# The row of maxima: a 32x32 block transpose on VectorE and four copies on ScalarE in place of two matmuls with minus the identity and one copy

## What was changed

VectorE writes the maxima of a unit's two halves into columns 0 and 32 of a zeroed 128x64 tile. After the second half it transposes the tile in blocks of 32x32 into `mturn`; rows 0, 32, 64 and 96 of that then hold 64 maxima each. ScalarE puts these four pieces, negated, into row 96 of `qst`. TensorE's two row matmuls go, and the first scores of a unit no longer wait for the row of the unit before.

```diff
-        mcol = a_sb("mcol", [P, 2, 2], f32r)
-        negid = a_sb("negid", [P, P], f32r)
+        mcol = a_sb("mcol", [P, 2, 2 * DH], f32)
+        mturn = a_sb("mturn", [P, 2, 2 * DH], f32)
...
             def max_scores(n, k, p, head=None):
                 st, q, _ = par_of(k)
-                if p == 0:
-                    wait(pe, s_mrow, n)
-                    if q == 0:
-                        wait(pe, s_stk[st], head)
-                else:
-                    wait(pe, s_red, 2 * n + 1)
+                wait(pe, s_red, 2 * n + p)
+                if p == 0 and q == 0:
+                    wait(pe, s_stk[st], head)
...
-            def max_row(n, k):
-                wait(pe, s_red, 2 * n + 2)
-                for p in range(2):
-                    last = mm(MX[0:1, p * P:(p + 1) * P], mcol[:, k % 2, p:p + 1], negid[:, :], True, True)
-                last.then_inc(s_mt, 1)
...
-                        if p == 0 and not (last and k == 7):
-                            max_row(n + 1, k + 1)
...
             def row_copy(n, k):
                 st, q, _ = par_of(k)
                 wait(act, s_mt, n + 1)
-                copy(qst[st][MROW:MROW + 1, q * QT:(q + 1) * QT], MX[0:1, 0:QT]).then_inc(s_mrow, 1)
+                row = qst[st][MROW:MROW + 1, q * QT:(q + 1) * QT].rearrange("o (p b t) -> o b p t", p=2, t=DH)
+                for b in range(P // DH):
+                    last = copy(row[:, b, :, :], mturn[b * DH:b * DH + 1, k % 2, :].rearrange("o (p t) -> o p t", p=2),
+                                scale=-1.0)
+                last.then_inc(s_mrow, 1)
...
             def take_max(n, k, p):
                 wait(dve, s_mx, 2 * n + p + 1)
-                nc.vector.tensor_reduce(mcol[:, k % 2, p:p + 1], MX[:, :], AX, ALU.max).then_inc(s_red, 1)
+                nc.vector.tensor_reduce(mcol[:, k % 2, p * DH:p * DH + 1], MX[:, :], AX, ALU.max).then_inc(s_red, 1)
+                if p == 1:
+                    wait(dve, s_mrow, n - 1)
+                    wait(dve, s_red, 2 * n + 2)
+                    nc.vector.transpose(mturn[:, k % 2, :], mcol[:, k % 2, :]).then_inc(s_mt, 1)
```

More of the change, by code:

```diff
@@ L253, in build @@
         s_ones = sem("s_ones")
-        s_negid = sem("s_negid")
         s_wload = sem("s_wload")
@@ L1004, in x_transpose @@
                 if j == 0:
-                    wait(pe, s_mrow, B * UNITS)
+                    wait(pe, s_red, 2 * B * UNITS)
                 wait(pe, t_xnl, j)
@@ L1078, in batch @@
                 conv(b, 3, 1)
-                max_row(n, 0)
                 conv(b, 3, 2)
@@ L1100, in _ @@
             pe.wait_ge(s_ones, 2)
-            pe.wait_ge(s_negid, 1)
             prepare(0, 2)
@@ L1217, in _ @@
             act.wait_ge(s_const, 7)
-            copy(negid[:, :], ident[:, :], scale=-1.0).then_inc(s_negid, 1)
             act.wait_ge(s_tri, 1)
@@ L1475, in _ @@
                 nc.vector.memset(f(kst[i][MROW:MROW + 1, :]), 1.0).then_inc(s_ones, 1)
+            nc.vector.memset(mcol[:, :, :], 0.0).then_inc(s_ones, 1)
+            dve.wait_ge(s_ones, 3)
             def weights(gs):
```

## The computation

```python
q = q * cos + rotate_every_two(q) * sin
k = k * cos + rotate_every_two(k) * sin
dots = jnp.einsum('bhid,bhjd->bhij', q, k) * SCALE
attn = jax.nn.softmax(dots, axis=-1)
attn = jnp.einsum('bhij,hg->bgij', attn, mix)
out = jnp.einsum('bhij,bhjd->bhid', attn, v)
```

## Where the time went without the edit

| what | before |
|---|---|
| time, median of 3 runs | 2858.82 us (2858.2 to 2859.89) |
| span of the profiled execution | 2878.6 us |
| TensorE matmul busy | 2768.2 us (96%) |
| VectorE busy | 2278.7 us (79%) |
| ScalarE busy | 1463.3 us (51%) |
| GpSimd busy | 1376.1 us (48%) |
| chain that ended last | TensorE 75%, VectorE 10%, ScalarE 4%, GpSimd 4% |
| row matmuls (MX from negid and mcol) | 512, median 222 ns |
| row copy (qst from MX, 1x256) | 256, median 372 ns |
| granted TensorE clock, 400 to 2400 us | 1.00 |

### Its profile

How to read it: one execution, slowest core, us unless ns; L and a number is a source line. 1 busy time by engine, 2 the same in 40 slices (tenths; PEclk the granted TensorE clock), 3 DMA queues, 4 the chain that set the end, 5 groups by cost and what they waited for, 6 DMA issues and landing times.

```text
span 2878.6 us, 50878 instructions
## 1 busy us (share of the span) xinstructions
PE 2768.2 (96%) x20202; PEld 2594.5 (90%) x20202; DVE 2278.7 (79%) x3471; ACT 1463.3 (51%) x1883; POOL 1376.1 (48%) x1049
## 2 busy tenths in 40 slices
PE   6999999999999999999999999999999999998896
PEld 5899989998999899998999899999999899987675
DVE  6777798778978898878887897888877888776554
ACT  3455445553555355544555355535554455566561
POOL 4344533544345524653354534553465335447663
PEclk9999999999999999999999999999999999999998
DMA  2556030102112111202111210211110201156675
GB/s 112 204 192 223 13 99 23 32 25 96 37 27 70 56 56 45 73 11 98 38 32 54 96 37 27 70 52 57 34 45 11 97 23 32 55 173 219 211 241 210
DMA packets 96338, 238.04 MB, mean 83 GB/s; under 512 B 19704, under 2 KB 24386, under 8 KB 96102
## 3 DMA queue, kind: packets, MB, share of 16 engines
q1 hardware_dynamic: 87014, 217.84, 23.1%
q0 software_dynamic: 9088, 16.94, 1.7%
HBM read 131.23 MB, written 105.30 MB: 82 GB/s over the span
## 4 chain that ended last, share of the span: by engine, by line
PE 75%; DVE 10%; ACT 4%; issue 4%; POOL 4%; another core or an unknown queue 2%; DMA 1%; SPq 0%; POOLq 0%; DVEq 0%; ACTq 0%
PE PV L748 49%; PE ST L748 13%; PE MX L748 12%; ACT h L1215 1%; DVE rt L1569 1%; DVE E L1564 1%; DVE ul L1523 1%; ACT xr L1215 1%; DVE E L1565 1%; POOL acc L635 1%; POOL rt L628 1%; ACT Eh L1215 0%; DVE mcol L1599 0%; DVE E L1541 0%
## 5 line engine op out<-in xcount | busy, mean ns | idle before, releaser
L635 POOL TENSOR_TENSOR acc<-acc,tmp 128x256 f32<-128x256 f32 x512 | 803.9, 1570 | 1202.0 <-DVE tmp L1614 1200.0
L1215 ACT ACTIVATE Eh<-ST 128x1024 fp32r<-128x1024 f32 x512 | 525.2, 1026 | 736.2 <-PE ST L748 736.2
L1599 DVE TENSOR_REDUCE mcol<-MX 128x1 fp32r<-128x1024 f32 x512 | 625.5, 1222 | 241.5 <-PE MX L748 240.8
L748 PE MATMUL PV<-vh,Eh 128*128 128x258 f32 x4096 | 766.5, 289 | 0.0
L748 PE MATMUL PV<-vh,El 128*128 128x258 f32 x4096 | 746.2, 284 | 0.0
L748 PE MATMUL PV<-vl,Eh 128*128 128x256 f32 x4096 | 736.3, 281 | 4.4 <-DVE vl L1594 4.4
L748 PEld LDWEIGHTS PV<-vh,Eh 128*128 128x128 f32 x4096 | 631.6, 190 | 50.8 <-issue 6.7
L1604 DVE TENSOR_TENSOR El<-E,Eh 128x1024 fp32r<-128x1024 f32 x512 | 643.2, 1256 | 0.4
L748 PEld LDWEIGHTS PV<-vl,Eh 128*128 128x128 f32 x4096 | 597.9, 189 | 6.1 <-DVE vl L1594 6.1
L748 PEld LDWEIGHTS PV<-vh,El 128*128 128x128 f32 x4096 | 597.0, 190 | 0.0
L1215 ACT ACTIVATE E<-ST 128x1024 f32<-128x1024 f32 x512 | 521.5, 1019 | 0.0
(11 more groups left out here) (270 smaller groups left out, 3343.4 us busy)
## 6 DMA issues: line engine op xcount, KB each, us to landing
rows<-xr SPq DMA_DIRECT2D x68, 520.0 KB, 6.4
stk<-rt SPq DMA_DIRECT2D x64, 512.0 KB, 2.8
kst<-stk SPq DMA_DIRECT2D x192, 128.0 KB
qst<-stk SPq DMA_DIRECT2D x192, 128.0 KB
wt<-wall SPq DMA_DIRECT2D x39, 514.0 KB
wt<-wall SPq DMA_DIRECT2D x39, 512.5 KB
xrow<-rows SPq DMA_DIRECT2D x39, 260.0 KB
xr<-in_x_dram SPq DMA_DIRECT2D x8, 512.0 KB, 3.3
```

Source lines behind the costliest of these rows:

```text
L635: nc.gpsimd.tensor_tensor(acc[:, ic, :], acc[:, ic, :], tmp[:, p, :], ALU.add).then_inc(s_acc, 1)
L748: return nc.tensor.matmul(o, w, m, start=start, stop=stop)
L1215: return nc.scalar.activation(o, i, func, **kw)
L1599: nc.vector.tensor_reduce(mcol[:, k % 2, p:p + 1], MX[:, :], AX, ALU.max).then_inc(s_red, 1)
```

## On the chip

The edit cost 1.3% of the run time.

| what | before | after |
|---|---|---|
| time, median | 2859.36 us (2858.2 to 2861.04) | 2896.73 us (2893.98 to 2898.42) |
| ratio to before, 95% interval | | 1.0127 (1.0115 to 1.0139) |
| span of the profiled execution | 2878.6 us | 2894.8 us |
| TensorE matmul busy | 2768.2 us (96%) | 2757.7 us (95%) |
| VectorE busy | 2278.7 us | 2316.0 us |

The kernel got slower by 37.4 us, and the attention alone has that: its last unit comes 2549.8 - 2511.9 = 37.9 us later.

What follows compares the result with a forecast made beforehand. TensorE was taken to bound the attention: 0.17 us saved in each of 256 units is 44 us, so 2858.8 becomes 2815; 5 us for late VectorE units gives 2820 us, 8 times in 10 between 2808 and 2845.

Steps and rivals of the forecast that it cites:

- TensorE bounds the attention, and the two row matmuls cost it 0.17 us per unit, 44 us in all.: Attention: TensorE's matmuls run back to back, so dropping two row matmuls saves 0.17 us per unit, 44 us over 256.
- A transpose of 64 columns on VectorE takes 0.3 us at most and goes into idle time.: VectorE after the last reduce: the block transpose adds some 0.3 us at most per 7.7 us unit, filling idle time.
- A copy of 64 takes 0.21 us, so four take 0.84 us and end 0.16 us before the row is needed, earlier if they overlap.: ScalarE after the transpose: copies of about 0.21 us end at 507.08, before the second scores' weight load at 507.24.
- The overlap that the prediction allowed for: ScalarE's four row copies: they end at 507.08 in a row, earlier if they overlap; no size given.
- The rival named in the prediction: ScalarE's copies take 0.37 us each, TensorE stands 0.48 us per unit, about 2938 us; slower of any kind had chance 0.09.
- 5 us off for units in which VectorE comes late.: Units where routing work or convolutions between images make VectorE late to the reduce: waits take 5 us off the gain.
- The slack of 0.16 us: Before the second scores' weight load: the four copies end at 507.08, the load comes at 507.24, so the row fits.

## Afterwards

### Why the prediction was wrong

The prediction was 2820 us, between 2808 and 2845, a gain of 39; measured was 2896.73 us, a loss of 37 us. A plain unit is here one in which the other engines have nothing extra to do.

- *TensorE bounds the attention, and the two row matmuls cost it 0.17 us per unit, 44 us in all.* This held. With one copy in place of the four and the transpose kept, a plain unit took 7.65 us, where it had taken 7.83 before, and the kernel 2822.84 us, 36 less than before.
- *A transpose of 64 columns on VectorE takes 0.3 us at most and goes into idle time.* This held too: it takes 0.246 us. It starts 0.10 us after the reduce ends, where 0.04 was taken. The same transpose, added to the kernel before and read by nobody, left it at 2860.56 us (ratio 1.0004, 0.9994 to 1.0014).
- *A copy of 64 takes 0.21 us, so four take 0.84 us and end 0.16 us before the row is needed, earlier if they overlap.* This step failed. The four take 1.05 us: each 0.253 us, and each starts 0.265 us after the one ahead, without any overlap. The 0.21 was read from a copy and an exponential whose source is PSUM; four copies of 64 out of PSUM, tried in the kernel before, indeed took 0.195 to 0.212 us. The new copies read SBUF, which took some 0.043 us more each. The overlap that the prediction allowed for would have made good for that, and it did not come. The row came at 504.76 us where TensorE would have loaded its weights at 504.66, and with 0.05 us from the last copy to the load 0.15 us of each plain unit were lost, next to the 0.17 saved. The rival named in the prediction, a high fixed cost that makes each copy take 0.37 us, had it right that the row is late in nearly every unit, but not the length of a copy.
- *5 us off for units in which VectorE comes late.* This term was far too small, and it looked at one engine only. The slack of 0.16 us was read from a single plain unit. All waits of the weight loads for the row went from 11.5 to 99.6 us. In 81 units VectorE's reduce starts late, and the weight load of the second scores is delayed by 32 us in all. In 47 more ScalarE itself is busy until after the transpose (normalising routed rows, splitting weights, squaring the next image), and there all that the copies take more is paid: one such unit's wait grew from 0.65 to 1.62 us, and the 47 add up to 48 us. This term alone would have put the time outside the range: with copies of 0.84 us in all, the delays would still be some 53 us and the kernel at some 2850 (an estimate: 99.6 less 0.15 in each of the 128 plain units and 0.21 in each of the others).

The main cause of the loss is that ScalarE's four copies run strictly one after the other, because each reads another partition (0, 32, 64, 96) than the one ahead. With all four reading the same partition, and nothing else changed, they started 147 ns apart, took 0.69 us, and the kernel took 2836.71 us: 60 us less than the changed kernel's 2896.73, and less than the 2859 us of before. The delay of the weight loads fell from 99.6 us to 39.9. Reading partition 32 in all four did nearly the same (2840.88 us). That the four then read the same 64 elements is not what lets them overlap: ScalarE's four normalisations of routed rows read four different groups of one tile, all from partition 0, and overlap by some 0.1 us each in the traces. Writing to neighbouring elements, with the four partitions kept, did nothing (2895.9 us). A further 14 us (2836.71 to 2822.84) come from there being four copies at all and not one: the single copy takes 0.415 us, the four 0.69, and the delay differs most where ScalarE is busy (29.0 against 18.7 us in the 47 units). Four copies from one partition also cost the kernel before, where the row matmuls leave less time: reading partition 0 of PSUM they took 0.52 us for 0.37, each plain unit's weight load went 0.12 us late, and the loss was 28 us.

The Trainium skill, "ScalarE: Activation LUTs", section "What ACT_TABLE_LOAD costs", gives an activation with immediate scale and bias as 186 ns plus 0.833 ns per element, for a tile of 128 partitions, and says that back-to-back ones overlap by about 93 ns. For 64 elements that is 239 ns, and for four 239 + 3 x 146 = 677 ns (an estimate from that page). The runs with one source partition agree: 238 ns, 91 ns of overlap, 0.69 us. The changed kernel does not: 253 ns, no overlap, 1.05 us. There the measurement decides.

What in the engine makes a change of the source partition so dear is not shown by these runs; they show that it is the change, and what it costs. Copies larger than 64 from several partitions were not tried.

### What to carry to other kernels

A result that ScalarE gathers from several partitions by small copies costs, as here, those copies one after the other, without the overlap that its neighbours otherwise had; count their starts, not only their lengths, and before trusting such a path look whether neighbouring instructions in the trace that overlap really share what yours will change. Take the length of a small copy from a row with the same kind of source, SBUF or PSUM. When work moves from a bound engine to an idle one, check the slack in every kind of unit, not in the plainest: an engine that is idle half of the time on average can still be the last one ready in a fifth of the units.

### What the runs showed of the hardware that was not expected

- ScalarE's copies of 1x64 start 146 to 163 ns apart when all read one partition of SBUF (0 or 32) and 265 ns apart when each reads another of the partitions 0, 32, 64 and 96; all of them wrote partition 96. The pattern of the destination, 64 neighbours or two runs of 32, made no difference.
- The start partition counts across instructions that lie between. After the last copy from partition 96 (or 32) two exponentials follow that read PSUM, and then work that reads SBUF from partition 0: it starts 25 ns after the exponential has ended, in 44 of 44 places. Where the copies read partition 0, or PSUM as in the kernel before, it starts 115 to 117 ns before that end.
- The destination seems to act in the same way: a row copy, which writes partition 96, starts 24 to 26 ns after the end of a neighbour that wrote from partition 0, in 29 of 29 places of the kernel before and 45 of 45 of the changed one. No run changed the destination's partition by itself.
- A copy of 64 from PSUM takes 195 ns, one from SBUF 238; a copy of 256 takes 372 ns from PSUM and 415 from SBUF: 43 ns more for SBUF in both cases. The copies from SBUF here also negate, but plain copies of 128x512 differ alike (593 to 598 ns from PSUM, 628 to 632 from SBUF), so it is not the sign.
- Two matmuls of one stationary column and 128 moving ones, of 222 ns each by their durations, took 0.17 to 0.18 us of TensorE's time together.
